# Writing out the hardware loops of a four-phase transformer kernel with constant waits

## What was changed

Every `Fori` is replaced by a Python loop over the same steps. The bodies are unchanged, so each engine executes the same data instructions in the same order; the counts in the waits and the addresses are now constants, and there is no branch and no register arithmetic. `wait_apart` becomes the plain `wait`, one wait in place of two.

```diff
@@ -67,32 +67,15 @@
         eng.wait_ge(sem, n)
 
 
-def wait_apart(eng, sem, n):
-
-
-    if not isinstance(n, int):
-        n = eng.to_reg(n)
-        eng.wait_ge(sem, 1)
-        eng.wait_ge(sem, n)
-    elif n > 0:
-        eng.wait_ge(sem, n)
-
-
 def lagged(it, s, lag, total=NT):
 
     return not isinstance(it, int) or 0 <= UNROLL * it + s - lag < total
 
 
-def steps(eng, body, peel, lag):
-
-    for it in range(peel):
-        for s in range(UNROLL):
-            body(it, s)
-    with eng.Fori(peel, NT // UNROLL - 1) as it:
-        for s in range(UNROLL):
-            body(it, s)
-    for s in range(UNROLL + lag + 1):
-        body(NT // UNROLL - 1 + s // UNROLL, s % UNROLL)
+def steps(eng, body, lag):
+
+    for n in range(NT + lag + 1):
+        body(n // UNROLL, n % UNROLL)
 
 
 def phase_attention0(nc, dram, const, sem, ctx):
...
@@ -489,7 +472,7 @@
                 nc.vector.bn_stats(st[q][:, u, :], res[q][:, u, :]).then_inc(sem["a_bn"], 1)
             if lagged(it, s, 3):
                 u, q = (s - 3) % TPS, ((s - 3) // TPS) % 2
-                wait_apart(dve, sem["a_bn"], n - 2)
+                wait(dve, sem["a_bn"], n - 2)
                 nc.vector.bn_aggr(mv[q][:, u, :], st[q][:, u, :]).then_inc(sem["a_var"], 1)
             if lagged(it, s, 0):
                 wait(dve, sem["a_norm"], n - 3)
...
@@ -546,14 +529,14 @@
                     bb, q = b - 3, 1 - par
                     if due == 1:
                         pool.wait_ge(sem["a_slot"], bb + 1)
-                        wait_apart(pool, sem["a_y"], TPS * (bb + 1))
+                        wait(pool, sem["a_y"], TPS * (bb + 1))
                         if isinstance(it, int) and bb == 0:
                             pool.wait_ge(sem["slots_zeroed"], 16 * UNROLL)
                     for u in which:
                         pool.indirect_dma_start(dram["slots"], bass.IndirectOffsetOnAxis(slot[q][:, u:u + 1], 0),
                                                 y[q][:, u, :], None, bounds_check=SLOTS - 1, oob_is_err=False)\
                             .then_inc(sem[f"a_scatter_out{q}"], 16)
-        steps(pool, body, 3, 15)
+        steps(pool, body, 15)
         pool.wait_ge(sem["moe_zeroed"], 16 * UNROLL)
         for q in range(2):
             pool.wait_ge(sem[f"a_scatter_out{q}"], 64 * NSEQ // 2)
@@ -588,13 +571,8 @@
 
     def turns(eng, body):
 
-        for par in range(2):
-            body(0, par, par == 0, False)
-        with eng.Fori(1, E0 // 2 - 1) as it:
-            for par in range(2):
-                body(it, par, False, False)
-        for par in range(2):
-            body(E0 // 2 - 1, par, False, par == 1)
+        for e in range(E0):
+            body(e // 2, e % 2, e == 0, e == E0 - 1)
 
     @block.sync
     def _(sp):
@@ -618,7 +596,7 @@
         def body(it, par, first, last):
             e = 2 * it + par
             pool.wait_ge(sem["b_token"], e + 1)
-            wait_apart(pool, sem["b_ys_sb"], 2 * e + 2)
+            wait(pool, sem["b_ys_sb"], 2 * e + 2)
             for t in range(NCAP):
                 pool.indirect_dma_start(dram["moe"], bass.IndirectOffsetOnAxis(token[par][:, t:t + 1], 0),
                                         ys[par][:, t, :], None, bounds_check=NT * P - 1, oob_is_err=False)\
@@ -758,14 +736,8 @@
 
     def rows_of(eng, body):
 
-        for it in (-1, 0, 1, 2):
-            for s in range(UNROLL):
-                body(it, s)
-        with eng.Fori(3, NT // UNROLL - 1) as it:
-            for s in range(UNROLL):
-                body(it, s)
-        for s in range(UNROLL + 13):
-            body(NT // UNROLL - 1 + s // UNROLL, s % UNROLL)
+        for n in range(-UNROLL, NT + 13):
+            body(n // UNROLL, n % UNROLL)
 
     @block.sync
     def _(sp):
@@ -817,7 +789,7 @@
             b = 2 * it + par
             if t == 0 and lagged(it, s, 12):
                 bb, q = b - 3, 1 - par
-                wait_apart(pool, sem["c_place"], bb + 1)
+                wait(pool, sem["c_place"], bb + 1)
                 for u in range(TPS):
                     pool.indirect_dma_start(dram["paired"], bass.IndirectOffsetOnAxis(place[q][:, u:u + 1], 0),
                                             x3[q][:, u, :], None).then_inc(sem[f"c_scatter_out{q}"], 16)
@@ -1107,13 +1079,13 @@
                 dve.wait_ge(sem["c_ge2"], b - 1)
                 nc.vector.tensor_tensor(hit2[:, :, :], hit[:, :, :], rev[:, :, :], ALU.mult).then_inc(sem["c_hit2"], 1)
             if t == 0 and lagged(it, s, -4):
-                wait_apart(dve, sem["c_bn1"], TPS * (b + 2))
+                wait(dve, sem["c_bn1"], TPS * (b + 2))
                 for u in range(TPS):
                     nc.vector.bn_aggr(mv[0][:, u, :], st[0][:, u, :]).then_inc(sem["c_var1"], 1)
             if lagged(it, s, 2):
                 if ln2:
-                    wait_apart(dve, sem["c_shift2"], b)
-                wait_apart(dve, sem["c_bn2"], n - 1)
+                    wait(dve, sem["c_shift2"], b)
+                wait(dve, sem["c_bn2"], n - 1)
                 u = (s - 2) % TPS
                 nc.vector.bn_aggr(mv[1][:, u, :], st[1][:, u, :]).then_inc(sem["c_var2"], 1)
             if gate1:
```

More of the change, by code:

```diff
@@ L203, in body @@
                 sp.dma_start(dram["weight_of"][bb], gweight[q][:, :]).then_inc(sem[f"a_meta_out{q}"], 16)
-        steps(sp, body, 3, 15)
+        steps(sp, body, 15)
         for q in range(2):
@@ L306, in body @@
                     .then_inc(sem["a_pj_ps"], 1)
-        steps(pe, body, 3, 15)
+        steps(pe, body, 15)
     @block.scalar
@@ L392, in body @@
                 nc.scalar.activation(lexp[:, :, :], lsub[:, :, :], ACT.Exp).then_inc(sem["a_gate_exp"], 1)
-        steps(act, body, 3, 15)
+        steps(act, body, 15)
     @block.vector
@@ L512, in body @@
                     .then_inc(sem["a_shift"], 1)
-        steps(dve, body, 3, 15)
+        steps(dve, body, 15)
     @block.gpsimd
```

## What the kernel has to compute

```python
x = layernorm(x + L0_attn(x))   # 8 heads of 16, softmax over the band |i - j| < 16
x = layernorm(x + L0_ffn(x))    # top-1 of 16 experts, capacity 640, 128 -> 512 (gelu) -> 128
x = layernorm(x + L1_attn(x))   # one head, causal over 512 tokens, q and k of 64 channels
x = layernorm(x + L1_ffn(x))    # top-2 of 8 experts, 128 -> 256 (silu) -> 128, weighted sum
```

## Baseline

| what | value |
|---|---|
| time, median of 3 | 1009.97 us (1008.92 to 1012.53) |
| profiled execution, its own time | 1007.52 us |
| span of the profiled execution | 1005.9 us |
| TensorE granted clock, mean | 0.907 of full speed |
| PE busy | 804.1 us (80%), 8254 matmuls |
| DVE busy | 620.1 us (62%), 2813 instructions |
| ACT busy | 539.8 us (54%), 1365 instructions |
| POOL busy | 456.6 us (45%), 549 instructions |
| DMA queues of kind instruction | q8: 45 packets, 0.74 MB; q14: 54 packets, 0.44 MB |

### Its profile

How to read it: one execution, slowest core, us unless ns; L and a number is a source line. 1 busy time by engine, 2 the same in 40 slices (tenths; PEclk the granted TensorE clock), 3 DMA queues, 4 the chain that set the end, 5 groups by cost and what they waited for, 6 DMA issues and landing times. The chain is left out here.

```text
span 1005.9 us, 27054 instructions
## 1 busy us (share of the span) xinstructions
PE 804.1 (80%) x8254; PEld 614.3 (61%) x8254; DVE 620.1 (62%) x2813; ACT 539.8 (54%) x1365; POOL 456.6 (45%) x549
## 2 busy tenths in 40 slices
PE   5898889999961999999248888888871599999960
PEld 2565555655651788888226555555551499999960
DVE  3787878888871121122035888888854478888870
ACT  2676666776661243343136777777741366666630
POOL 3456455555553154554400223322333347777775
PEclk8999999999985899999758999999975699999995
DMA  3745234342411343342054422212000677777620
GB/s 88 249 170 138 73 70 89 66 92 60 88 42 37 105 133 111 117 127 90 18 172 154 144 62 65 63 35 60 22 22 22 191 215 215 198 216 207 192 59 1
DMA packets 117806, 107.48 MB, mean 107 GB/s; under 512 B 20949, under 2 KB 93152, under 8 KB 117707
## 3 DMA queue, kind: packets, MB, share of 16 engines
q1 hardware_dynamic: 102363, 76.43, 28.8%
q0 software_dynamic: 12768, 28.00, 7.8%
q10 hardware_dynamic: 2576, 1.87, 0.6%
HBM read 69.75 MB, written 42.75 MB: 112 GB/s over the span
## 5 line engine op out<-in xcount | busy, mean ns | idle before, releaser
L822 POOL DMA_INDIRECT scratch_paired<-c_x,c_place x64 | 62.9, 983 | 205.7 <-DVE c_x L1175 191.1
L533 POOL TENSOR_TENSOR a_prob<-a_prob,a_rinv 128x512 f32<-128x512 f32 x64 | 66.9, 1045 | 124.7 <-DVE a_rinv L497 122.7
L623 POOL DMA_INDIRECT scratch_moe<-b_ys,b_token x80 | 77.7, 971 | 100.5 <-DVE b_ys L695 77.5
L670 ACT ACTIVATE b_hT<-b_ps_h 128x320 f32<-128x320 f32 x128 | 55.9, 437 | 98.7 <-PE b_ps_h L648 87.8
L1292 PE MATMUL d_ps_h<-d_xsT,d_w 128*128 128x128 f32 x728 | 99.9, 281 | 0.0
L1267 POOL DMA_INDIRECT out<-d_y,d_dest x91 | 91.0, 1000 | 16.9 <-POOL d_y L1254 12.1
L1302 PE MATMUL d_ps_y<-d_w_mine,d_hT 128*128 128x128 f32 x728 | 96.7, 276 | 0.0
L1292 PEld LDWEIGHTS d_ps_h<-d_xsT,d_w 128*128 128x128 f32 x728 | 90.0, 195 | 2.5 <-DVE d_xsT L1408 1.5
L1324 ACT ACTIVATE d_hT<-d_ps_h 128x512 f32<-128x512 f32 x91 | 54.3, 597 | 65.8 <-PE d_ps_h L1292 65.8
L1302 PEld LDWEIGHTS d_ps_y<-d_w_mine,d_hT 128*128 128x128 f32 x728 | 89.3, 193 | 0.0
L658 PE MATMUL b_ps_y<-b_w,b_hT 128*128 128x128 f32 x640 | 75.6, 277 | 0.7 <-issue 0.6
(11 more groups left out here) (229 smaller groups left out, 1970.4 us busy)
## 6 DMA issues: line engine op xcount, KB each, us to landing
d_w<-scratch_w_pairs SPq DMA_DIRECT2D x91, 256.0 KB
b_w<-in_w SPq DMA_DIRECT2D x32, 256.0 KB
d_xs<-scratch_paired SPq DMA_DIRECT2D x91, 65.5 KB
scratch_slots<-a_zeros POOLq DMA_DIRECT2D x8, 645.0 KB, 4.4
b_xs<-scratch_slots SPq DMA_DIRECT2D x16, 322.5 KB
a_xT<-in_xT SPq DMA_DIRECT2D x16, 256.0 KB
a_kexp<-a_kT SPq DMA_DIRECT2D x128, 32.0 KB
scratch_moe<-a_zeros POOLq DMA_DIRECT2D x8, 512.0 KB, 4.0
```

The costliest lines, as they stand in the source:

```text
L533: nc.gpsimd.tensor_tensor(e, e, rinv[t][:, :].rearrange("p (h a) -> p h a", a=1) .to_broadcast([P, H0, WIN]), ALU.mult).then_inc(sem["a_no ...
L623: pool.indirect_dma_start(dram["moe"], bass.IndirectOffsetOnAxis(token[par][:, t:t + 1], 0), ys[par][:, t, :], None, bounds_check=NT * P - ...
L670: nc.scalar.activation(hT[par][:, k, HALF * half:HALF * half + HALF], p_h[u % 4][:, 0:HALF], ACT.Gelu_apprx_tanh).then_inc(sem["b_gelu"], 1)
L822: pool.indirect_dma_start(dram["paired"], bass.IndirectOffsetOnAxis(place[q][:, u:u + 1], 0), x3[q][:, u, :], None).then_inc(sem[f"c_scatt ...
```

## On the chip

Change in run time: +0.62%.

Written out, the kernel takes 1016.7 us (median of 7, 1011.22 to 1019.63) against 1008.29 us of the kernel before, measured beside it (median of 7, 1005.26 to 1012.53). The ratio is 1.0062, 95% interval 1.0036 to 1.0087: 0.6% slower; the two medians lie 8.4 us apart. The profiled execution took 1018.55 us, with a span of 1016.9 us.

The account below looks back on a forecast made before the run. The prediction took waits for other engines' data to hide loop costs in the first phase and a full TensorE to bound the experts phase. Sum: 1010 - 3 - 0 - 0 = 1007 us, range 1000 to 1013 us.

Parts of the forecast that it names:

- The step that failed: First phase: two written-out batches (40 to 72 us) and two looped (180 to 212 us) both take 32 us, so loops cost nothing.
- The 8 us that were to come back: First phase, 124 to 180 us: three batches take some 56 us instead of 48, perhaps from SyncE's computed addresses and register waits.
- The term of 3 us: First phase, irregular part: a bit over a third of the 8 us excess comes back, 3 us.
- The other phases: Experts phase, TensorE busy 20.00 of 20 us, and third phase, same work looped or written out: gain 0 each.
- The other side: First and third phase: fetching straight code or shifted loads and scatters cost short stalls of 2 us, 1014 us; slower 0.11.

## Review

### Why the prediction was wrong

**What was forecast.** No change, 1007 us, because written-out and looped turns of the kernel before seemed to run at the same pace, with up to 3 us back in the first phase. Measured: 1008.29 before and 1016.7 us after, ratio 1.0062 [1.0036, 1.0087].

**The main cause.** TensorE's code in the first phase has to be brought in by DMA for every turn when the loop is written out, in packets of 16 KB (queue 8 of the profile). A turn is eight steps, that is two sequences. In the kernel before, four of its eight turns were a loop whose code, once fetched, was reused: between the query projection of sequence 9 and that of sequence 15 one such packet came, and the six batches (a batch is the time from one projection to the next) took 102.9 us. Written out, 14 packets came and the batches took 112.2 us. With TensorE alone written out the kernel lost the same (1.0065 [1.0035, 1.0094], 112.0 us); with all engines but TensorE written out it lost 0.2% (102.2 us). That it is the fetching and not TensorE's missing register arithmetic is read from the traces: in the two batches of the loop's first turn, where every kernel fetches this code, they take 37.5 to 38.9 us with the register work and 38.0 to 38.8 us without; in the next turn they take 33.2 to 34.3 us where the loop reuses its code, and 35.6 to 39.1 us where it is fetched. No run shows it by the time of the whole kernel: with TensorE's loop cut into four loops of one turn it lost 1.0% [0.37%, 1.64%], but the register arithmetic was gone there too, and with two loops of two turns, which keep it and add a third of the fetching, the time was not told from no change (1.0006 [0.9979, 1.0032]).

The Trainium skill (Runtime: NRT & Kernel Launch, section Instruction fetch mechanics) says that instruction memory is refilled in blocks of 16 KiB while the engine executes and that crossing a block is "mostly hidden". This case agrees on the block for TensorE's queue, 1.10 MB in 67 packets; the packets of the other instruction queue are of 8 KB (0.55 MB in 67), and there the measurement decides. It agrees for TensorE itself: of 23.7 us in its longer idle stretches, with TensorE alone written out, 20.6 us end at a data load. It disagrees for the kernel, 9 us in six batches. The same section gives the cost of branches as a reason why kernels "prefer full unrolling where possible"; here the measurement decides the other way.

**The step that failed: comparing the wrong turns.** The prediction set two written-out batches, from the stretch at 40 us to the one at 72 us, against two looped ones, from 180 to 212 us, read 32 us for both, and took it that the loop neither costs nor gives. By the start times in the records the pairs took 32.2 and 33.5 us; stretches of 4 us don't tell them apart. And they don't do the same work. At 40 us the pipeline isn't full yet: the first normalised tile is written at 48.3 us, the gate's matmuls begin at 60.1 us, the stores of the slots and the scatter at 74.7 us. The early pair had four code packets, the looped pair none, so its lighter work hid what the fetching costs. Behind 75 us the batches with packets took 20.0 and 16.7 us written out and 18.2 and 19.6 us in the loop's first turn, and the next batches of the loop, once its code is reused, 16.5 to 16.9 us. This like comparison was in the trace of the kernel before. Which part of the added work matters isn't shown. It is not the scatter alone: with the scatter left out and the loops kept, the early pair took 31.3 us and a pair in the loop (projections 9 to 11) 33.3 us. (The scatter is the indirect store of the normalised rows into the experts' slots.)

**The 8 us that were to come back.** The prediction read three batches from 124 to 180 us as 56 us in place of 48 and put the 8 us down, in part, to SyncE's computed addresses and register waits. By the start times the three took 53.2 us (19.6, 17.1 and 16.5), and three looped batches without packets take 50.4 us, so some 3 us were there and not 8. The slow one lies in the loop's first turn, in which TensorE's code is fetched: the last packet ahead of the reuse comes at 150.1 us. With SyncE alone written out nothing came back that can be seen (1.0013 [0.9991, 1.0036], at most 0.9 us); it did issue the xT load (the next sequence's input, transposed) about 0.5 us earlier in the batch, without effect. The term of 3 us is not borne out.

**The other phases.** That the write-out buys nothing in the experts phase and in the third phase was right: 142.8 and 142.5 us, 215.2 and 215.6 us before and after. With the first phase alone written out the loss was all there (1.0080 [1.0048, 1.0111]).

**The other side, as it was named.** The prediction had code fetching as its strongest rival, with a few short stalls and 1014 us, and gave slower 0.11. That straight code has to be fetched was the right mechanism, and the size is near: 4 us were named, 6.3 us is the ratio's measure (1.0062 times 1008.29 us is 1014.5) and 8.4 us that of the medians. But all of it lies in the first phase and none in the third, and it is not TensorE that stalls for its code. That the price came so near is partly luck. The rival was given too little weight: the 54 and 45 code packets were on the page, and the prediction did not ask where they lay.

**Through what it acts.** TensorE doesn't wait for its code: where it stands before a sequence's key projection, its weight load begins 0.1 us behind the landing of the xT load that the projection reads. The packets run beside the batch's own transfers, and two of these are needed at short notice: the xT load, for which two buffers are there, and the scatter, whose landing ScalarE needs before it may overwrite the normalised rows. TensorE's wait for xT rose from 4.7 to 8.3 us over these batches. An issue of SyncE's key spreading (eight DMAs that set each sequence's keys apart by head) takes 0.59 us, and up to 1.4 us in these two kernels where a 16 KB packet runs beside it; all behind it in the queue leaves later. With TensorE alone written out the xT load left 5.3 us behind the last query projection (mean of projections 9 to 14) in place of 4.2 us, and from issue to landing it took no longer (5.2 us against 5.5). There it is the late issue and not a slow transfer that makes TensorE wait. In the full change the load left 0.4 us later and took 0.4 us longer (5.8 us). With the scatter left out, TensorE's write-out still cost 4.1 us (996.04 to 1000.15), and 4.0 in place of 9.1 us in the six batches, so the scatter may carry a part; four executions each don't settle how much. That a packet holds up the issue and the landing is what the coincidences suggest, by which means is open, and no run moved a packet alone to show it. One batch of the kernel before took 19.0 us with no packet in it: a batch slips for other reasons too.

### What to carry to other kernels

A hardware loop can save more than code size: here its later turns fetched nothing. Before a loop on the engine with the most instructions is written out, look where the instruction queues' packets lie and whether the batches with them are longer than those without; compare only turns that do the same work, by start times and not by stretches. In this kernel straight code on TensorE cost time in the phase in which loads and stores arrive just in time. In the experts phase, where TensorE is full (20.00 of 20 us), and in the third phase it cost nothing that can be seen, though four more code packets came in each. What spares the third phase was not tried. And before a kernel is taken as a control, look in its records whether what it was to keep is still there: a loop of a single turn kept its branch and lost its register arithmetic.

### What the hardware showed unexpectedly

- TensorE's loop of eight steps is some 4.7 packets of code: with TensorE alone written out 59 packets of queue 8 came in place of 45, 14 more for three more turns. It was reused without a fetch: no queue 8 packet from 150.1 to 262.1 us in the kernel before.
- A DMA issue of the key spreading on SyncE, 0.59 us and never above 0.67 us when alone from 100 to 290 us in the ten traces, took up to 1.84 us when a 16 KB code packet ran beside it, though the code was TensorE's and not SyncE's.
- 1229 recorded control instructions fewer bought nothing that can be seen. 439 of them are in the first phase, where writing out all engines but TensorE took 0.2% more time; the rest left the experts phase at 142.5 us (142.8 before) and the third phase at 215.6 us (215.2 before).
